# Store queue, transpose order, a late weight slice and masking out of PSUM in a pipelined linear-attention layer

### What is the reference?

```python
def attn(x, Wq, Wk, Wv, Wo):                 # causal linear attention
    q, k, v = heads(x @ Wq.T), heads(x @ Wk.T), heads(x @ Wv.T)
    q, k = phi(rope(q)), phi(rope(k))        # phi = elu + 1
    def step(carry, qkv):
        K_sum, KV = carry
        K_sum = K_sum + k_t
        KV = KV + k_t[..., :, None] * v_t[..., None, :]
        num = einsum('bhd,bhde->bhe', q_t, KV)
        den = maximum(einsum('bhd,bhd->bh', q_t, K_sum), 1e-6)
        return (K_sum, KV), num / den[..., None]
    return scan(step) @ Wo.T

x = x + attn(layernorm(x), Wq, Wk, Wv, Wo)
x = x + einsum('bsi,oi->bso', layernorm(x), sign(weight))
```

### What was edited?

The causal mask is one operation on VectorE over all 16 heads, after four copies by ScalarE; it becomes two, one that reads half of A straight from PSUM (banks 2 and 3) and one over the half that ScalarE copies (banks 0 and 1). TensorE waits for the two separately. The stores of chunks 28 to 31 go from GpSimd to SyncE. In the last loop step (i = 31), where there is no further chunk, the transpose of the second LN of chunk 25 stands ahead of those of q and k of chunk 31. On GpSimd, the load of wf's last slice moves behind the transpose of LN of chunk 7, and the load of x of chunk 8 moves ahead of it.

```diff
@@ outputs (TensorE)
-                pe.wait_ge(a_A, 4 * (c + 1))
+                pe.wait_ge(v_mask, 2 * c + 1)
...
-                pe.wait_ge(v_mask, c + 1)
-                for b in range(4):
+                pe.wait_ge(v_mask, 2 * c + 2)
+                for b in (2, 3, 0, 1):
@@ steps of TensorE
-            pe.wait_ge(a_A, 24)
+            pe.wait_ge(a_A, 12)
...
-                pe.wait_ge(a_A, 4 * i)
+                pe.wait_ge(a_A, 2 * i)
@@ causal (VectorE)
-                ve.wait_ge(a_A, 4 * (c + 1))
+                else:
+                    ve.wait_ge(p_Y, c)
                 av = Asb[:].rearrange("p (h t) -> p h t", t=128)
-                ve.tensor_tensor(out=av, in0=av,
-                                 in1=maskt[:].unsqueeze(1).broadcast_to([128, H, 128]),
+                half = maskt[:].unsqueeze(1).broadcast_to([128, H // 2, 128])
+                ve.wait_ge(p_A, 2 * c + 1 + pairs_of_A(c).index(1))
+                ve.tensor_tensor(out=av[:, 8:16, :],
+                                 in0=R[:, 2 * 512:4 * 512].rearrange("p (h t) -> p h t", t=128),
+                                 in1=half, op=ALU.mult).then_inc(v_mask, 1)
+                ve.wait_ge(a_A, 2 * (c + 1))
+                ve.tensor_tensor(out=av[:, 0:8, :], in0=av[:, 0:8, :], in1=half,
                                  op=ALU.mult).then_inc(v_mask, 1)
@@ evict_A (ScalarE)
-                for n, g in enumerate(pairs_of_A(c)):
-                    ac.wait_ge(p_A, 2 * c + n + 1)
-                    for b in (2 * g, 2 * g + 1):
-                        ac.copy(Asb[:, b * 512:(b + 1) * 512], bank(b)).then_inc(a_A, 1)
+                ac.wait_ge(p_A, 2 * c + 1 + pairs_of_A(c).index(0))
+                for b in range(2):
+                    ac.copy(Asb[:, b * 512:(b + 1) * 512], bank(b)).then_inc(a_A, 1)
@@ loads (GpSimd)
             load_x(7)
+            load_x(8)
             gp.wait_ge(d_kT[0], slotq(4))
+            load_r(1)
+            gp.wait_ge(d_1T[1], slot1(7))
             load_w(wf, wf_d, "wf", 3)
-            load_r(1)
-            gp.wait_ge(d_kT[1], slotq(5))
-            load_x(8)
-            gp.wait_ge(d_1T[1], slot1(7))
             load_r(2)
             load_x(9)
-            for i in range(I0, N + 7):
+            for i in range(I0, N + 4):
...
-            store(N - 1)
@@ steps of SyncE
-                transpose_qk(i)
-                transpose_ln2(i - 6)
+                    transpose_qk(i)
+                    transpose_ln2(i - 6)
+                else:
+                    transpose_ln2(i - 6)
+                    transpose_qk(i)
...
-            sy.wait_ge(v_res2, 2 * N)
-            sy.dma_start(out=out_d[(N - 1) * 128:N * 128, 512:],
-                         in_=x_buf(N - 1)[:, 512:]).then_inc(s_last, 16)
-            sy.wait_ge(s_last, 16)
+            for c in range(N - NR, N - 1):
+                sy.wait_ge(v_res2, 2 * (c + 1))
+                sy.dma_start(out=out_d[c * 128:(c + 1) * 128, :],
+                             in_=x_buf(c)[:]).then_inc(s_last, 16)
+            for half in range(2):
+                cs = slice(half * 512, (half + 1) * 512)
+                sy.wait_ge(v_res2, 2 * (N - 1) + half + 1)
+                sy.dma_start(out=out_d[(N - 1) * 128:N * 128, cs],
+                             in_=x_buf(N - 1)[:, cs]).then_inc(s_last, 16)
+            sy.wait_ge(s_last, 16 * (NR + 1))
```

More of the change, by code:

```diff
@@ L940, in store @@
             def store(c):
[L942 to L945, removed]
+                gp.wait_ge(v_res2, 2 * (c + 1))
+                gp.dma_start(out=out_d[c * 128:(c + 1) * 128, :],
+                             in_=x_buf(c)[:]).then_inc(s_out[c % NR], 16)
             load_w(wq, wq_d, "wq", 0)
@@ L972, in _ @@
             load_x(7)
+            load_x(8)
             gp.wait_ge(d_kT[0], slotq(4))
+            load_r(1)
+            gp.wait_ge(d_1T[1], slot1(7))
             load_w(wf, wf_d, "wf", 3)
-            load_r(1)
-            gp.wait_ge(d_kT[1], slotq(5))
-            load_x(8)
-            gp.wait_ge(d_1T[1], slot1(7))
             load_r(2)
             load_x(9)
-            for i in range(I0, N + 7):
-                c = i - 7
+            for i in range(I0, N + 4):
                 if i < N:
                     gp.wait_ge(d_kT[(i - 1) % 2], slotq(i - 1))
-                if has(c - 1):
-                    store(c - 1)
+                if has(i - 8):
+                    store(i - 8)
                 if has(i + 3):
@@ L991, in _ @@
                     load_r(i - 4)
-            store(N - 1)
             for j in range(NR):
-                gp.wait_ge(s_out[j], 16 * (N // NR))
+                gp.wait_ge(s_out[j], 16 * (N // NR - 1))
         @block.sync
```

### What did one profiled run look like?

One profiled execution on the slowest core, in us unless ns is written; L12 is line 12 of the kernel. 1 busy time (PEld: TensorE's weight loads), 2 busy tenths in 40 slices (PEclk: granted clock), 3 DMA queues, 4 the chain that ended last, 5 costly groups with the idle time before them and its releaser, 6 DMA issues.

```text
span 677.0 us, 13739 instructions; the slowest of 8 cores (672.0 to 677.0 us)
## 1 busy us (share of the span) xinstructions
PE 626.7 (93%) x4597; PEld 303.4 (45%) x4666; DVE 467.2 (69%) x696; ACT 356.9 (53%) x571; POOL 63.0 (9%) x115
## 2 busy tenths in 40 slices
PE   3889888999999999999999999999999999996993
PEld 1335444444444444444444444444444444442441
DVE  4148886777777778777777787777777877755661
ACT  3338675765654555556545555565454555642230
POOL 6100000100000000000000000000000000000000
PEclk9999999899999999999999999999999999997997
DMA  8999998957687666666776755668866764656253
GB/s 174 177 177 191 173 190 115 191 123 151 154 171 154 156 133 131 159 144 156 172 164 135 158 129 141 149 156 172 163 137 145 128 156 116 127 125 140 63 129 120
DMA packets 179300, 100.58 MB, mean 149 GB/s; under 512 B 161760, under 2 KB 162016, under 8 KB 179232
## 3 DMA queue, kind: packets, MB, share of 16 engines
q1 hardware_dynamic: 160752, 41.77, 37.7%
q0 software_dynamic: 18480, 57.94, 32.3%
HBM read 53.81 MB, written 16.78 MB: 104 GB/s over the span
## 4 chain that ended last, share of the span: by engine, by line
PE 79%; DMA 12%; issue 2%; DVE 2%; SPq 2%; ACT 0%; POOL 0%; DVEq 0%; ACTq 0%; POOLq 0%
PE R L175 70%; DMA xs<-x 9%; PE R L301 2%; PE R L244 2%; DMA kT<-phi 2%; PE R L293 1%; PE kva L271 1%; DMA lnAT<-lnA 1%; SPq L1003 1%; SPq L1004 1%; PE kva L175 1%; PE kvb L175 1%; DMA lnBT<-lnB 1%; DVE bn L514 0%; SPq L1011 0%
## 5 line engine op out<-in xcount | busy, mean ns | idle before, releaser
L175 PE MATMUL R<-wo,YT 128*128 128x512 bf16 x468 | 107.9, 384 | 4.3 <-issue 3.9
L175 PE MATMUL R<-wf,lnBT 128*128 128x512 bf16 x430 | 99.8, 386 | 6.7 <-DMA lnBT<-lnB 6.6
L175 PE MATMUL R<-wk,lnAT 128*128 128x512 bf16 x461 | 104.7, 379 | 0.2
L175 PE MATMUL R<-wv,lnAT 128*128 128x512 bf16 x462 | 104.6, 379 | 0.1
L175 PE MATMUL R<-wq,lnAT 128*128 128x512 bf16 x435 | 99.0, 379 | 4.6 <-issue 3.9
L559 DVE TENSOR_TENSOR rot<-qk,tabS_s 128x2048 bf16<-128x2048 bf16 x32 | 39.2, 1225 | 61.4 <-ACT qk L786 61.2
L175 PEld LDWEIGHTS R<-wo,YT 128*128 128x128 bf16 x496 | 46.6, 98 | 56.2 <-issue 2.6
L819 ACT CAST Asb<-R 128x512 bf16<-128x512 f32 x128 | 65.9, 610 | 10.2 <-PE R L244 10.2
L780 ACT CAST qk<-R 128x512 bf16<-128x512 f32 x64 | 36.8, 588 | 62.2 <-PE R L175 56.6
L175 PEld LDWEIGHTS R<-wv,lnAT 128*128 128x128 bf16 x464 | 45.1, 98 | 54.3
L175 PEld LDWEIGHTS R<-wk,lnAT 128*128 128x128 bf16 x464 | 45.1, 98 | 54.1
(11 more groups left out here) (100 smaller groups left out, 683.8 us busy)
## 6 DMA issues: line engine op xcount, KB each, us to landing
xs<-x POOLq DMA_DIRECT2D x30, 512.0 KB, 5.2
xr<-x POOLq DMA_DIRECT2D x29, 512.0 KB, 4.2
out<-xr POOLq DMA_DIRECT2D x29, 512.0 KB, 4.2
wq<-wqT POOLq DMA_DIRECT2D x4, 512.0 KB, 16.4
wk<-wkT POOLq DMA_DIRECT2D x4, 512.0 KB, 24.1
wv<-wvT POOLq DMA_DIRECT2D x4, 512.0 KB, 33.8
wo<-woT POOLq DMA_DIRECT2D x4, 512.0 KB, 45.1
wf<-wfT POOLq DMA_DIRECT2D x4, 512.0 KB, 26.9
```

Source lines behind the costliest of these rows:

```text
L175: m = pe.matmul(bank(b), lhs[:, k, :], w[:, k * D + half * 512:k * D + half * 512 + 512], start=(k == 0), stop=(k == 7))
```

### What were the times without the change?

| what | value |
|---|---|
| time, median of 3 runs | 677.66 us (676.77 to 679.76) |
| the profiled execution: time, span of its slowest core | 678.77 us, 677.0 us |
| spans of the eight cores | 672.0 to 677.0 us |
| granted TensorE clock, mean of a core | 0.985 to 0.989 |
| busy PE, DVE, ACT, POOL | 626.7 (93%), 467.2 (69%), 356.9 (53%), 63.0 us (9%) |
| chain that ended last, by engine | PE 79%, DMA 12%, issue 2%, DVE 2%, SPq 2% |

### What happened to the run time?

Change in run time: -1.6%.

The changed kernel takes 667.28 us (median of five runs) against 677.66 us before. One of the five fell into the chip's slower state (762.7 us) and is left out of the ratio and of the range of the others, 665.5 to 668.25 us. The ratio is 0.984, with a 95% interval of 0.9821 to 0.986, so it is 1.6% faster. 666.7 us had been forecast. The sum was met, but its terms were not. The table cuts the span of the slowest core of either profiled execution (core 4 before, core 0 after) and the median of the eight cores at the same four events, read from the traces: the first scores matmul of chunk 7, that of chunk 30, the end of VectorE's last addition, the end of the span.

The account below looks back on a forecast made before the run. TensorE was taken as the limit in the steady loop, with its few long waits at the two ends. From 677.7 us, 9.0 for the tail and 2.0 for the start came off, giving 666.7 us, range 662.5 to 671.0.

Parts of the forecast that it names:

- The LN order: After the last loop step: TensorE's 6.6 us wait for chunk 25's LN and 2.4 us of slow matmuls go, 9.0 us.
- The stores: End of the program: the last store still follows the last addition, so moving the others to SyncE gives about 0.
- The mask: VectorE's masking: 0.61 us more per chunk, twice that perhaps on the first chunks' chain; in the loop it fits.
- its fear that VectorE's slack would prove too small: Loop: 0.61 us per step over 25 steps (15 us) outweighs the tail, giving 684 us; slower had chance 0.03.
- the credit of 3.5 us: Ahead of chunk 5's scores: TensorE's kT wait shrinks by at most 3.5 us; with the mask's cost, 2 us credited.

### Why the forecast of 666.7 us was met, and where its terms were wrong

The change makes the kernel faster for two reasons, both at the end of the program: the last store no longer has GpSimd's final drain of 8.39 us behind it (the drain starts earlier and runs beside the last work), and TensorE no longer waits for the LN of chunk 25. With both parts put one after the other into a kernel that has plain copies in place of the DMA transposes, the first took 6.7 us off (672.54 to 665.87) and the second 6.5 (to 659.41). The rest of the change, new mask and new order of the loads, costs 1.2 us there.

**The LN order: right.** The prediction took a wait of 6.6 us and 2.4 us of slow matmuls behind it off the path, 9.0 us. From the scores of chunk 30 to the last addition the median core went from 61.9 to 53.0 us, 8.9. On the slowest core it is 7.4, because TensorE, now earlier, waits 1.3 us for the transposed Y of chunk 31. The reading of the row holds: LN was ready, the transpose stood in a queue behind others, and the wait cost its own length and then, with the granted clock at 0.50, some more.

**The stores: the step that failed.** "The last store still follows the last addition, so moving the others to SyncE gives about 0." The first half is true, the conclusion is not. The span did not end with the last store. In the trace of the kernel before, the last addition ends at 667.2, SyncE's store of the last half has landed by 670.5, and then no engine is busy and no data moves until 677.0. The prediction put nothing down for these 6.5 us and did not ask who was last. It was GpSimd: at the end of its block it drains for 8.39 us, and it started to only at 668.4, since it had issued stores up to the last but one and had to wait until they had landed. In the changed kernel it starts 12 us earlier, and on the slowest core the program ends when the last store has landed: 2.4 us behind the last addition instead of 9.8. With the stores moved alone, in the kernels with copies, this stretch went from 9.9 to 3.3 us on the median core, and the others kept within 0.3 us. The transfers themselves are hardly faster: the first half of chunk 31 landed 2.3 us after GpSimd had issued it and 2.2 us after SyncE had. The Trainium skill (Trainium Kernel Development and Optimization, Key Constraints) has the DMAs of both queues run on the same DMA engines and interleave, and these rows do not speak against it.

Two things about this end stay open. The drain is not wholly hidden: on five of the eight cores of the changed kernel it is still the last to end, about 1 us behind SyncE. Moving one more store away from GpSimd might win about that on those cores (an estimate from these rows; it was not run). And of the 7.4 us on the slowest core 6.3 are the drain; the other 1.1 come from the very last store, which landed in 2.0 us instead of 3.1. It took 2.0 to 2.1 us on every core of the kernels with the new mask, with transposes or copies, and 2.9 to 3.1 in those with the old mask; why is not shown.

**The mask: right in kind, wrong in size and in reach.** It was charged 1.2 us of the first chunks, as VectorE's extra time on their chain. It costs 1.8 us: from the first scores of chunk 0 to those of chunk 6 the kernels with copies take 73.1 us on the median core with the old mask and 74.9 with the new one, whichever order the loads have. With the transposes, the four cores of the kernel before that have no long wait for a transfer there take 73.1 us, and five cores of the changed kernel 74.9. By the rows, two mechanisms add up. VectorE is 0.68 us longer per chunk: the half out of PSUM takes 1217 ns for 1024 elements, where the old mask took 1.22 us for 2048. The Trainium skill (VectorE: DVE Perf Modes, Why PSUM operands drop a tier) has f32 operands from PSUM at the single rate, and the rows agree. The other was missed: the outputs are written over banks 2 and 3, so the part of them that needs only the state (line 293) has to wait for VectorE to have read those banks, where it used to wait for ScalarE's copies. It waits 1.3 us for that in chunk 1, and about 1 us in chunk 5; with the old mask put back in the kernel with copies, only the later part (line 301) waited for the mask, 0.4 us each time. ScalarE's saving (356.9 to 327.9 us busy) buys nothing that the runs show. In the loop the prediction was right: 23 steps take 445.4 us on the slowest core of both kernels, so its fear that VectorE's slack would prove too small in the loop is out.

**The loads: the credit of 3.5 us did not come.** The wait of 3.5 us for kT ahead of chunk 5's scores is indeed gone. But in the kernel before only cores 2 and 4 had it in that length, core 0 waited 2.0 us for kT and the others 1.1 or less; it stood in the sum because core 4 was the slowest. In the changed kernel's slowest core, core 0, other waits for transposed tiles stand in its place: 0.7 and 0.8 us for kT of chunks 4 and 6, and 3.1 us for the transposed LN of chunk 8, which landed 11.6 us after it was issued, beside two loads. The kT of chunk 6 was issued 3.5 us behind the late slice of wf and landed 9.1 us after its issue, against 4.4 in the kernel before. Five of the eight cores show no wait for a transposed tile there. Start to scores of chunk 7 is 4.6 us longer on the slowest core, 3.0 on the median core, where 2 us less had been forecast. Of either figure 1.8 us is the mask, and 0.7 to 0.8 lies ahead of the first scores, before any part of the change is reached. With copies, which have none of these waits, the order of the loads makes no difference that can be told. How much of the remainder (2.0 us on the slowest core, 0.5 on the median) the late slice of wf causes, and how much the mask's delay, which shifts every transfer against the others, was not tried with transposes and stays open.

So the forecast was met by luck: 7.4 us not foreseen at the end stood against 6.6 us too much hoped for at the start (2.0 gained, 4.6 lost) and 1.6 in the tail (9.0 and 7.4).

### What carries over to other kernels?

Where a program ends with several us in which no engine works and no bytes move, look at the end of the block, engine by engine, before calling it fixed: an engine with a long drain should get its last work early, and the engine with the short one the last store. Look at all cores, since the time is that of the slowest and a wait on that core need not stand on the others. Where an operation is moved to read PSUM directly, ask what writes those banks next, since the reader has become the one that frees them. And in a fixed order of issues, put a tile that is ready ahead of one that is not, above all at the last step, where the steady order has lost its reason.

### What did the hardware show that was not expected?

The drain at the end of the block takes 8.39 us on GpSimd in the kernels where it issues all stores but the last half, and 8.14 us in those whose last four chunks SyncE stores; 7 ns on SyncE, 1.25 us on ScalarE, 0.70 us on VectorE, 4.08 us on TensorE. On GpSimd it begins 0.07 us after the last store that it issued has landed. In the latter kernels that store took 4.3 to 6.0 us to land, during which GpSimd had nothing else to do, and the drain was 8.14 us each time. What sets its length no run shows.
